# A two-layer field-interaction kernel: zero matmuls at the start, and another order and other buffers for the first groups

## What was changed

TensorE multiplies a tile of zeros three times, once VectorE has set it, ahead of its wait for the first rows; the shift matrices get 128 rows instead of 64 (the lower half zero), and the shifts wait for both halves of the first tile. VectorE makes split group 6 ahead of group 5, and both ahead of layer-2 group 0; group 4's products go to another buffer (`pairs2`), and layer-2 products go through the three buffers in the opposite order. The coarse rows of groups 4 and 5 land in buffers 1 and 2 of `h_coarse`, and those of 6 are loaded ahead of those of 5. Group 5 is made tile by tile. GpSimd's first help for layer 2 moves behind two low parts of group 6, and two roundings of group 6 move ahead of a copy on ScalarE.

```diff
+WARM = 3
 def vector_order():
-    for q in range(WHOLE):
+    for q in (*range(WHOLE - 1), WHOLE, WHOLE - 1):
         yield 1, q
     yield 2, 0
-    yield 1, WHOLE
     yield 2, 1
...
+EARLY = {4: 1, 5: 2}
...
-        shifts = [y_sb[0:F, P * k:P * k + P] for k in range(2)]
+        shifts = [y_sb[:, P * k:P * k + P] for k in range(2)]
+        zeros = pairs1[:, 0, 0, 0:HALF]
...
-            return pairs2[:, q - 1] if q in (2, 3) else pairs1[:, q % PAIRS1]
+            return pairs2[:, (1, 2, 1)[q - 2]] if q in (2, 3, 4) else pairs1[:, q % PAIRS1]
...
-            return pairs2[:, (g + 1) % PAIRS2]
+            return pairs2[:, -(g + 1) % PAIRS2]
...
+        def coarse_rows(q):
+            return h_coarse[:, EARLY[q]] if q in EARLY else x_coarse[:, q % XC]
...
             load_coarse(4)
             load_fine(1, 2, 2)
+            load_coarse(6)
             load_coarse(5)
-            load_coarse(6)
             sp.dma_start(w2[:], w2t).then_inc(w2_loaded, 16)
-            for g in range(-HC, 0):
+            rotate_hidden(-HC)
+            load_coarse(7)
+            for g in range(1 - HC, 0):
                 rotate_hidden(g)
-            load_coarse(7)
             load_fine(2, 0, 2)
             load_coarse(8)
             rotate_hidden(1)
+            load_fine(2, 2, 1)
+            load_fine(2, 3, 1)
             load_coarse(9)
-            load_fine(2, 2, 1)
             rotate_hidden(2)
-            load_fine(2, 3, 1)
...
-            help2(1)
             for k in range(FIRST_K - 1, LAST_K + 2):
                 square_rests(k)
                 for a in range(NA + 1):
+                    if a == 2 and k < FIRST_K:
+                        help2(1)
...
+            nc.vector.memset(zeros, 0.0).then_inc(zeros_made, 1)
...
-            group1(5)
+            group1(6)
+            dve.wait_ge(copied, copies(seq1(5)))
+            for a in range(NA - 1):
+                tile1(5, a)
...
             group2(0)
-            group1(6)
             reduce1(0)
             group2(1)
             group1(7)
...
-                                          x_fine[0:F, 0, 0, h * HALF:(h + 1) * HALF], start=True, stop=True)
+                                          x_fine[:, 0, 0, h * HALF:(h + 1) * HALF], start=True, stop=True)
...
+            pe.wait_ge(zeros_made, 1)
+            for k in range(WARM):
+                nc.tensor.matmul(coarse_ps[:, 1, 0:HALF], zeros[:, 0:P], zeros, start=True, stop=True)
             pe.wait_ge(first_rows, 16)
+            pe.wait_ge(first_fine[0], 16)
...
             copy1(4)
+            copy1(6)
             copy1(5)
             read_direct(0)
             read_hidden(0)
             copy2(0)
             split_diag()
-            copy1(6)
+            round_high(6, 0)
+            round_high(6, 1)
             copy2(1)
-            round_high(6, 0)
-            for a in range(1, NA):
-                round_high(6, a)
+            round_high(6, 2)
+            round_high(6, 3)
```

More of the change, by code:

```diff
@@ L163, in cin_program @@
         z_out = z2[:, (GRP - 1) % 2, 0:2 * P].rearrange("p (k o) -> p k o", k=2)
-        shifts = [y_sb[0:F, P * k:P * k + P] for k in range(2)]
+        shifts = [y_sb[:, P * k:P * k + P] for k in range(2)]
         whole_squares = relus
+        zeros = pairs1[:, 0, 0, 0:HALF]
+        zeros_made = sem("zeros_made")
         first_rows = sem("first_rows")
@@ L174, in cin_program @@
         xc_ready = [sem(f"xc_ready{k}") for k in range(XC)]
+        early_rows = {k: sem(f"early_rows{k}") for k in EARLY.values()}
         hc_ready = [sem(f"hc_ready{k}") for k in range(HC)]
@@ L232, in xc_count, with coarse_ready @@
         def xc_count(q):
-            return 32 * (q // XC)
+            return 32 * (q // XC - (q > max(EARLY)))
+        def coarse_rows(q):
+            return h_coarse[:, EARLY[q]] if q in EARLY else x_coarse[:, q % XC]
+        def coarse_ready(engine, q):
+            if q in EARLY:
+                engine.wait_ge(early_rows[EARLY[q]], 32)
+            else:
+                engine.wait_ge(xc_ready[q % XC], xc_count(q))
         def weights(q, k):
@@ L284, in load_coarse @@
                     return
[L285 to L288, removed]
+                last = q - XC
+                while last in EARLY:
+                    last -= XC
+                if q not in EARLY and last >= XC:
+                    sp.wait_ge(copied, copies(seq1(last)))
+                    if last in HELPED1:
+                        sp.wait_ge(helped1_made, HELPED1.index(last) + 1)
                 for u in range(2):
-                    sp.dma_start(x_coarse[F * u:F * u + F, q % XC],
-                                 x_rows(xT, 8 * (q % L1G + 1), q // L1G)).then_inc(xc_ready[q % XC], 16)
+                    sp.dma_start(coarse_rows(q)[F * u:F * u + F], x_rows(xT, 8 * (q % L1G + 1), q // L1G)).then_inc(
+                        early_rows[EARLY[q]] if q in EARLY else xc_ready[q % XC], 16)
             def rotate_hidden(last):
@@ L302, in rotate_hidden @@
                 sp.wait_ge(hidden_made, 2 * (g // L2G + 1))
+                for q in EARLY:
+                    if last < 0 and EARLY[q] == j:
+                        sp.wait_ge(copied, copies(seq1(q)))
+                        sp.wait_ge(helped1_made, HELPED1.index(q) + 1)
                 if last >= 0:
@@ L396, in _ @@
                     pool.wait_ge(shift_zero, 3 * n + k + 1)
-                    nc.gpsimd.affine_select(out=shift, in_=shift, compare_op=ALU.not_equal, fill=1.0,
+                    nc.gpsimd.affine_select(out=shift[0:F], in_=shift[0:F], compare_op=ALU.not_equal, fill=1.0,
                                             base=F * k - 8 * (n + 1), pattern=[[-1, P]],
@@ L413, in help1 @@
             def help1(q):
-                pool.wait_ge(xc_ready[q % XC], xc_count(q))
+                coarse_ready(pool, q)
                 if q < L1G:
@@ L418, in help1 @@
                     pool.wait_ge(fine_ready[1], fine_count(1))
-                    pool.wait_ge(tiles1_used, 2 * NA)
-                nc.gpsimd.tensor_tensor(products1(q)[:, NA - 1], x_fine[:, q // L1G, NA - 1], x_coarse[:, q % XC],
+                    pool.wait_ge(tiles1_used, 3 * NA if q == 4 else 2 * NA)
+                nc.gpsimd.tensor_tensor(products1(q)[:, NA - 1], x_fine[:, q // L1G, NA - 1], coarse_rows(q),
                                         ALU.mult).then_inc(helped1_made, 1)
@@ L457, in help2 @@
                     rotated_ready(pool, g)
+                if g < 2:
+                    pool.wait_ge(tiles1_used, (L1G + g) * NA)
                 if g >= PAIRS2:
@@ L495, in group1 @@
                 dve.wait_ge(copied, copies(s))
-                if q in (4, 5):
+                if q in (5, 6):
                     dve.wait_ge(tiles1_used, 2 * NA)
-                elif q > 5:
+                elif q > 6:
                     dve.wait_ge(tiles1_used, (q - PAIRS1 + 1) * NA)
@@ L512, in group2 @@
                 dve.wait_ge(copied, copies(s))
+                if g < 2:
+                    dve.wait_ge(tiles1_used, (L1G + g) * NA)
                 if g == 2:
@@ L553, in _ @@
             dve.wait_ge(copied, copies(seq1(4)))
-            dve.wait_ge(tiles1_used, 2 * NA)
+            dve.wait_ge(tiles1_used, 3 * NA)
             for a in range(NA - 1):
@@ L628, in whole1 @@
                     pe.wait_ge(helped1_made, HELPED1.index(q) + 1)
-                elif a == last_tile(q) or q in (3, 5):
+                elif a == last_tile(q) or q == 3:
                     pe.wait_ge(pairs_made, seq1(q) + 1)
@@ L635, in whole1 @@
                 else:
-                    pe.wait_ge(first_pairs, 3 * (NA - 1) + a + 1)
+                    pe.wait_ge(first_pairs, 3 * (NA - 1) + (NA - 2) * (q - L1G) + a + 1)
                 for h in range(2):
@@ L783, in copy1 @@
                 s = seq1(q)
-                act.wait_ge(xc_ready[q % XC], xc_count(q))
+                coarse_ready(act, q)
                 if s >= 2:
                     act.wait_ge(pairs_made, s - 1)
-                nc.scalar.activation(coarse_ps[:, s % 2], x_coarse[:, q % XC], ACT.Copy).then_inc(copied, 1)
+                nc.scalar.activation(coarse_ps[:, s % 2], coarse_rows(q), ACT.Copy).then_inc(copied, 1)
             def copy2(g):
```

## What the kernel has to compute

```
def _cin_layer(x0, hidden, W, b, n_fields, h_prev):
    Wr = W.reshape(W.shape[0], n_fields, h_prev)
    z = jnp.einsum('ofh,bef,beh->boe', Wr, x0, hidden) + b[:, None]
    return jax.nn.relu(z)
x0 = jnp.transpose(x, (0, 2, 1))
z1 = _cin_layer(x0, x0, W1, b1, F, F)                      # 128 outputs
direct1, nxt = (z1[:, :H1, :], z1[:, H1:, :])
hidden1 = jnp.transpose(nxt, (0, 2, 1))
z2 = _cin_layer(x0, hidden1, W2, b2, F, H1)                # 64 outputs
out = jnp.concatenate([direct1, z2], axis=1)
return jnp.sum(out, axis=-1)
```

## The kernel as it stood

| What | us |
|---|---|
| median of three runs | 1653.87 |
| the profiled execution's own time | 1653.83 |
| its span | 1652.0 |
| TensorE busy (share of the span) | 1639.0 (99%) |
| VectorE busy | 1565.0 (95%) |
| GpSimd busy | 1555.8 (94%) |
| ScalarE busy | 1173.0 (71%) |
| TensorE busy, 0 to 10 us | 5.65 |
| TensorE busy, 60 to 70 and 70 to 80 us | 9.32 and 7.34 |
| TensorE idle at 62.73 us, before layer-2 group 1 | 0.68 |
| granted TensorE clock, 70 to 80, 80 to 90, 90 to 100 us | 0.98, 0.68, 1.00 |
| square sums of chunk 0 (from 11.47 us) and of chunk 1 (from 43.41 us), four matmuls each | 2.08 and 1.13 |
| share of DMA engines, 10 to 30 us and 30 to 40 us | 1.04 and 0.62 |

### One profiled run, no edit

The page is one execution under the profiler, slowest core; times in us unless marked ns, Lnnn a source line. Parts: engine busy times, 40 slices in busy tenths (PEclk is TensorE's granted clock), DMA queues, the critical chain, the costliest instruction groups (busy, mean ns, idle before and its releaser), DMA issues.

```text
span 1652.0 us, 19906 instructions
## 1 busy us (share of the span) xinstructions
PE 1639.0 (99%) x7204; PEld 868.8 (53%) x7204; DVE 1565.0 (95%) x464; ACT 1173.0 (71%) x1318; POOL 1555.8 (94%) x706
## 2 busy tenths in 40 slices
PE   8999999999999999999999999999999999999998
PEld 3445545555455455455555554554555545545542
DVE  5799999999999999999999999999999999999977
ACT  2577776777777777767777777777677777777752
POOL 3699999999999999999999999999999999999984
PEclk9999999999999999999999999999999999999999
DMA  8786567676567665676665676656767667766433
GB/s 208 188 191 155 137 154 178 148 164 149 141 166 172 162 152 140 154 178 148 163 150 141 169 172 160 154 138 153 177 149 163 150 144 166 172 160 154 114 77 79
DMA packets 78083, 255.67 MB, mean 155 GB/s; under 512 B 14496, under 2 KB 15648, under 8 KB 77856
## 3 DMA queue, kind: packets, MB, share of 16 engines
q1 hardware_dynamic: 77840, 254.34, 64.8%
q10 hardware_dynamic: 144, 0.07, 0.0%
HBM read 136.38 MB, written 0.52 MB: 83 GB/s over the span
## 4 chain that ended last, share of the span: by engine, by line
PE 97%; DVE 1%; ACT 1%; POOL 1%; issue 0%; DMA 0%; ACTq 0%
PE z L683 54%; PE z L653 26%; PE z L662 13%; PE z L638 2%; PE z L615 2%; DVE pairs L501 1%; POOL low L447 1%; PE coarse_ps L595 0%; ACT high L810 0%; DMA x_fine<-xT 0%; PE z L603 0%; ACT h_base L821 0%; DVE pairs L520 0%; ACT pairs L768 0%; ACT coarse_ps L787 0%
## 5 line engine op out<-in xcount | busy, mean ns | idle before, releaser
L447 POOL TENSOR_TENSOR low<-pairs,high 128x1024 fp32r<-128x1024 f32 x488 | 1156.3, 2391 | 32.8 <-ACT high L810 32.8
L520 DVE TENSOR_TENSOR pairs<-x_fine,coarse_ps 128x3072 f32<-128x3072 f32 (+1 forms) x256 | 977.7, 3860 | 9.0 <-PE z L683 8.6
L683 PE MATMUL z<-pairs,w 128*64 128x512 f32 x4096 | 895.4, 595 | 0.7 <-DVE pairs L520 0.7
L810 ACT ACTIVATE high<-pairs 128x1024 fp32r<-128x1024 f32 x488 | 501.5, 1053 | 284.1 <-DVE pairs L501 180.0
L683 PEld LDWEIGHTS z<-pairs,w 128*64 128x64 f32 x4096 | 289.1, 137 | 574.4 <-issue 572.1
L501 DVE TENSOR_TENSOR pairs<-x_fine,coarse_ps 128x4096 f32<-128x4096 f32 (+1 forms) x124 | 545.7, 4402 | 44.2 <-PE z L662 40.7
L653 PE MATMUL z<-high,w_lo 128*128 128x512 f32 x976 | 380.5, 390 | 0.0
L653 PE MATMUL z<-high,w_hi 128*128 128x512 f32 x976 | 380.5, 390 | 0.0
L461 POOL TENSOR_TENSOR pairs<-x_fine,h_coarse 128x1024 f32<-128x1024 f32 x125 | 298.4, 2387 | 15.1 <-DMA h_coarse<-h_base 9.2
L800 ACT ACTIVATE coarse_ps<-h_coarse 128x1024 f32<-128x1024 f32 x217 | 220.9, 1018 | 75.3 <-DMA h_coarse<-h_base 62.4
L662 PE MATMUL z<-low,w_hi 128*128 128x512 f32 x976 | 242.0, 390 | 2.7 <-POOL low L447 2.7
(11 more groups left out here) (38 smaller groups left out, 262.8 us busy)
## 6 DMA issues: line engine op xcount, KB each, us to landing
h_coarse<-h_base SPq DMA_DIRECT2D x434, 256.0 KB, 4.4
x_coarse<-xT SPq DMA_DIRECT2D x252, 256.0 KB, 6.9
x_fine<-xT SPq DMA_DIRECT2D x128, 256.0 KB, 7.1
x_fine<-xT SPq DMA_DIRECT2D x64, 512.0 KB, 6.7
pairs<-h_base SPq DMA_DIRECT2D x14, 256.0 KB, 5.1
pairs<-w1t SPq DMA_DIRECT2D x8, 256.0 KB, 10.2
w<-w2t SPq DMA_DIRECT2D x1, 1024.0 KB, 7.0
y<-y_sb SPq DMA_DIRECT2D x8, 64.0 KB
```

Source lines behind the costliest of these rows:

```text
L447: nc.gpsimd.tensor_tensor(low1[:, q % PAIRS1, a], pairs1[:, q % PAIRS1, a], high1[:, t % HIGHS].bitcast(fp32), ALU.subtract).then_inc(lo_m ...
L520: nc.vector.tensor_tensor(products2(g)[:, 0:n], x_fine[:, c % FINE, 0:n], spread(s, n), ALU.mult).then_inc(pairs_made, 1)
L683: mm = nc.tensor.matmul(z2[F * h:F * h + F, c % 2], w2[:, NA * b + a, :], products2(g)[:, a, h * HALF:(h + 1) * HALF], start=(b == 0 and a ...
L810: nc.scalar.activation(high1[:, t % HIGHS], pairs1[:, q % PAIRS1, a], ACT.Copy).then_inc(hi_made, 1)
```

## Timing with the edit

The edit hardly moved the run time (-0.49%).

The changed kernel took 1645.73 us (median of five, 1643.31 to 1646.17) against 1653.51 us (1652.10 to 1654.09) for the kernel before, measured beside it: a ratio of 0.9951, 95% interval 0.994 to 0.9961, or 7.8 us less. Its profiled execution took 1646.0 us, with a span of 1644.2 us; the span before was 1652.0 us.

A forecast was written before the change was run, and what follows sets the result against it. TensorE, busy 99% of the span, was the bound; 4.8 us at the start plus 5.9 us at split groups allowed 10.7, VectorE supply 7.9 plus about 1.5; 8.9 us was taken, giving 1645.0 us, range 1641.0 to 1650.5.

The forecast's parts named there:

- 8.9 us less: Whole kernel: gain taken, with TensorE able to gain 10.7 us and VectorE supplying 7.9 plus about 1.5 us of slack.
- The start, 4.8 us: First 18 us: zero products and full-height shifts end half speed sooner; 6.6 us less 1.8, about 4.8 us.
- 1.8 us of later shifts: Kernel start: zero products at half speed delay the shifts to near 6.2 us instead of 4.35.
- The split groups, 5.9 us of waits and slow clock: Around 62 to 97 us: earlier supply removes TensorE idle of 0.68, 1.07, 1.60 us and the slow 64 matmuls.
- all supply 7.9 us earlier: Groups 6 and 7: VectorE makes group 6 at 39.02 us, ending group 7 near 60.2 instead of 68.1 us.
- The 1.5 us of slack: VectorE's supply: slack of about 1.5 us it had before, added to the 7.9 us.
- the 10.7 us: TensorE's possible gain: 4.8 us at the start plus 5.9 us of idle and slow clock.
- VectorE's back-to-back work: VectorE from group 6 at 39.02 us works without gaps, ending group 7 near 60.2 us.
- Afterwards TensorE keeps the lead: Behind the split groups: TensorE is the bound again and keeps the 8.9 us gained.

## Looking back

### Why the prediction was right, and where its terms were off

The main cause of the gain is that TensorE's losses at the front of the kernel went away: half-speed matmuls in the first 18 us, waits for products and low parts up to 80 us, and a burst of 64 matmuls at a lowered clock behind them. One profile of each kernel shows it: 4.91 us are won by the time group 4 begins (39.56 us instead of 44.47), 2.02 us more by the start of the 64 matmuls (two waits of 1.07 and 1.60 us became one of 1.59, one of 0.68 us vanished), 1.35 us in those 64 (15.10 us instead of 16.45), and 0.44 us is lost again by the next burst: 7.84 us, which is the difference of the spans, 7.8 us. Taken apart, the new start alone (zeros and 128-row shifts in the kernel before) took 3.1 us less than the kernel before, the new order alone 5.0 us less. The prediction said 1645.0 us, that is 8.9 us less; measured were 1645.73 us, 7.8 us less.

**The start, 4.8 us: right in size.** The terms were 3.7, 0.95 and 2.0 us of half speed in the shifts, the square sums and the first 64 products, less 1.8 us of later shifts; measured were 3.59 (7.19 to 3.60), 0.95 (2.08 to 1.13), 1.90 (30.01 to 28.11) and 1.54 (5.89 against 4.35). With the start alone in the old order, group 4 began 4.42 us earlier and the time fell by 3.1 us (0.9979, 0.997 to 0.9988). In that old order everything behind followed TensorE, the waits included. The size is not the same in every execution: measured again, the changed kernel began group 4 at 40.30 us, 4.17 us earlier than before.

**What made the early speed: the full height was the part that mattered, the zeros hardly.** The prediction took zeros and 128-row shifts as one. With both on 64 rows TensorE worked from 1.46 us on and its pace still doubled only near 20.9 us, 5.2 us into the first products on 128 rows; in the kernel before, with 64-row shifts only, it was near 17.9 us, 4.4 us into them, and with the new order alone and the same shifts near 16.1 us, 2.6 us into them. Without any zeros, but with the shifts on 128 rows from 5.49 us, the pace doubled near 9.3 us, and the kernel took 7.9 us less than the one before (0.9951, 0.9937 to 0.9965), as much as the whole change in its first measurement. Against the new order alone, which has 64-row shifts and no zeros either, it began group 4 2.76 us earlier (40.69 us against 43.45) and took 2.9 us less (1644.33 against 1647.23 us). With zeros on 128 rows group 4 began 0.39 and 1.13 us earlier still in the two profiles of the changed kernel, but the times do not tell with and without zeros apart: 1645.73 and 1643.73 us with, 1644.33 us without. The Trainium skill, on the page "TensorE: Matmul & The Clock Gate", section "Part 1: The HAM clock gate", says of the low clock that "the default state is throttled, and activity releases the throttle"; the traces agree where matmuls ran on 128 rows, with one fp32 weight load in 0.85 us at first and in 0.43 us later, the ratio of the two levels, 1.2 and 2.4 GHz; through the 12.2 us of matmuls on 64 rows (1.46 to 13.70 us) the pace stayed at one load in 0.85 us.

**The split groups, 5.9 us of waits and slow clock: the mechanism right, the supply over-rated.** With the new order alone (no zeros, 64-row shifts), the waits at 62 to 80 us were gone, the 64 matmuls took 14.15 us, and the kernel took 5.0 us less (0.997, 0.9958 to 0.9981). With start and order together the prediction expected VectorE to make group 6 from 39.02 us and so all supply 7.9 us earlier; in the profile it began at 40.52 us, since the coarse rows of group 6 had landed only near 39.4 us, and the supply of group 7 came 6.83 us earlier. That term was 1.1 us too large. The 1.5 us of slack that the prediction added to it do not show either: the 64 matmuls began 6.93 us earlier, hardly more than the supply. One wait of 1.59 us stayed, and behind it the granted clock was 0.83 from 70 to 80 us. The 8.9 us itself was picked between the 7.9 us of supply and the 9.4 us with that slack, not worked out; that it came within 1.1 us of the 7.8 measured is in part luck.

**What was not foreseen: the landing of one load decides the last 2 us.** The same program, measured again, took 1643.73 us, 9.5 us less than before (0.9947, 0.9934 to 0.9959). In that profile group 6 was made from 37.71 us, no wait at group 7 was left, the 64 matmuls took 13.96 us, and the span was 10.3 us shorter than before, near the 10.7 us that the prediction gave a TensorE held up by nothing. The ten timed executions of the two measurements fall into two bands, 1643.31 to 1643.73 us (five) and 1644.92 to 1646.17 us (five); the median fell in the upper band the first time and in the lower one the second, which is the difference between 7.8 and 9.5 us. That late rows are a cause and not a companion was shown by a delay: with the 1 MB load of `w2` put ahead of the coarse rows of groups 6 and 5, group 6 was made from 42.01 us, waits of 1.08, 1.60 and 0.84 us came, and the kernel took 4.4 us more than the changed kernel beside it (1648.11 against 1643.73 us). So the limit the prediction named, supply against a TensorE that is 4.8 us ahead, is real, but it lies in the queue of loads, not in VectorE's back-to-back work: from group 6 to the end of group 7 VectorE took 20.76 us, where the prediction had 21.2.

**Do the parts overlap or add up?** Start alone 3.1 us, order alone 5.0 us, sum 8.1 us; both 7.8 us in one measurement and 9.5 us in the other. They add up as far as the intervals (about 0.001 either way, 1.5 to 2.1 us) can tell. The thought tested first, that one part covers nearly all of the other's gain, does not hold: the kernel with zeros and shifts on 64 rows ended 3.3 us behind the one with the new order alone, by nearly its full lag of 3.5 us at group 4 (one execution).

**Afterwards TensorE keeps the lead: right behind 101 us.** 7.84 us at 101 us are 7.85 us at the last transpose (1640.01 against 1647.86 us). Ahead of that the prediction had no term for split group 9, where 0.44 us of the lead was lost, and 0.96 us (11.27 to 10.31 us) in the profile of the second measurement, with a wait of 0.49 us for ScalarE.

Open: why the front's loads landed up to 2.8 us apart in profiles of one program. The delay is there early: the DMA engines were as busy in both profiles, but moved less from 10 to 20 us in the late one (the last three numbers are granted clock, DMA share and GB/s; the late profile first), the rows of group 3 were copied at 25.88 us against 23.12, and the load of group 6's rows, which waits for the copy of group 2's, was issued at 21.13 us against 19.33.

```profile
10.00:20.00 10.00, 10.00 (x26) 4.29 (x23) 8.66 (x10) 0.00 (x0) 0.00 (x0) 1.00 1.04 243
10.00:20.00 10.00, 10.00 (x26) 4.18 (x25) 9.95 (x13) 1.70 (x3) 1.38 (x3) 1.00 1.05 285
```

The profiles tie 1646.0 us to late rows and 1643.56 us to early ones; that the other timed runs of the changed kernel, 1643.3 to 1646.2 us, differ for the same reason was not shown. Which edit of the new order (group 6 ahead of group 5, the spare buffers, the loads, GpSimd's and ScalarE's turns) removed the waits was not shown either: they were only run together.

### What to carry to other kernels

Look at the pace of the first matmuls, not only at whether TensorE is busy: with 64-row shifts this kernel gave away 6.6 us in the first 18, and shifts on 128 rows, half of the matrix zeros, brought back 2.8 us of it by group 4 (40.69 us instead of 43.45, both in the new order) without a matmul more. When a fix brings the leading engine forward, follow the supply back to what it waits for now; here it was one coarse load in a full queue, and 4.3 us of delay in it cost 4.4 us at the end. A wait of 1.6 us can cost more than itself: in one profile the 64 matmuls behind it took 15.1 us instead of 14.0 at a granted clock of 0.83, in another the clock stayed at 1.00 behind a wait as long.

### What the runs showed of the hardware

- The granted-clock column reads 1.00 for the first 10 us of every profile here, while the matmuls went at half pace (0.85 us a record against 0.43). At the start the pace of the records tells the clock, the column does not; later the column agrees (0.68 from 80 to 90 us in the kernel before, where 64 matmuls took 16.52 us).
- The clock does not fall behind every wait of the same length: it read 0.83 from 70 to 80 us, with a wait of 1.59 us of TensorE, in the first profile of the changed kernel, and 1.00 from 70 to 90 us, with waits of 1.60 and 0.84 us, where the load of `w2` stood ahead.
- The moment at which the pace doubles is not fixed: in two profiles of the changed kernel, both at work from 1.45 us, it came between 5.0 and 5.8 us and between 6.7 and 7.4 us, so that group 4 began at 39.56 and 40.30 us. With 64-row shifts and no zeros it came 4.4 us into the first products on 128 rows in the kernel before and 2.6 us into them with the new order alone. The Trainium skill, on the page "TensorE: Matmul & The Clock Gate", section "Part 1: The HAM clock gate", likewise reports one kernel with 6, 11 or 14 slow matmuls in different runs.
